# Joining two program blocks of a decoder layer, and reordering the first and last tiles of its feed-forward

## The diff under test

The q, k, v block and the attention block become one block, each engine going on from one to the other by semaphores. In it, head 0 of the first group is scored after the last k unit and head 1 between the two v tiles, with their lowest values and exponents; heads 2 and 3 come after the v tiles. At the start TensorE first does 20 small matmuls on a spare bank, and the rope tables are turned after the fourth unit and not ahead of the first. The first feed-forward tile is turned and split behind the last tiles of the cross attention, and of its first rows' statistics the second is measured later. The last feed-forward tile is projected chunk by chunk (gates and A first), and its expert product, sum, statistics and store are done in pieces.

```diff
+        sb("totals_place", [P, 3 * GQ * TPB + 2 * P])
...
+        state.update(qkv_made=made, qkv_summed=summed, qkv_copied=copied, qkv_stored=stored, qkv_rest=rest)
...
-            pe.wait_ge(made, 6)
-            pe.wait_ge(cs_spread, 2)
-            for n in range(2):
-                for t in range(TPB):
-                    last = nc.tensor.transpose(ps[:, 6 + n, t * P:(t + 1) * P], raw[:, n, t * P:(t + 1) * P], ident[:])
-                last.then_inc(table_turned, 1)
+            pe.wait_ge(made, 8)
+            keep_busy(nc, c, pe, ps[:, 5, :], KEEP_START)
             for k in range(KD):
                 pe.wait_ge(x0_split, k + 1)
                 for u in range(NB8):
                     if u % 4 == 0:
                         pe.wait_ge(w_split, 2 * k + 1 + u // 4)
+                    if k == 0 and u == 4:
+                        pe.wait_ge(cs_spread, 2)
+                        for n in range(2):
+                            for t in range(TPB):
+                                last = nc.tensor.transpose(ps[:, 6 + n, t * P:(t + 1) * P], raw[:, n, t * P:(t + 1) * P], ident[:])
+                            last.then_inc(table_turned, 1)
                     if k == 0 and u == 6:
...
+                if b == B - 1 and u >= NQK - 1 and u < NU - 1:
+                    if u == NQK - 1:
+                        pe.wait_ge(copied, len(units) - 4)
+                    state["score_head"](pe, u - NQK + 1)
...
+                    if b == B - 1 and u == NQK:
+                        state["raise_head"](act, 1)
...
-                if 1 <= u <= NQK:
+                if 1 <= u < NQK:
...
+                if b == B - 1 and u == NQK - 1:
+                    state["raise_head"](act, 0)
+                if u == NQK - 1:
+                    round_qk(r)
...
+                    if n == 0:
+                        spread_tables()
...
+                if b == B - 1 and u == NQK - 1:
+                    state["lowest_head"](dve, 0)
...
+KEEP_START = 20
+
+
+def keep_busy(nc, c, pe, bank, times):
+
+    for _ in range(times):
+        nc.tensor.matmul(bank[:, 0:2 * P], c.identb[:], c.maskb[:], start=True, stop=True)
...
+        def score_head(pe, j):
+            for u in range(UNITS):
+                score_by(pe)(0, 0, 0, j, u, first=True)
...
-            for j in range(GQ):
-                for u in range(UNITS):
-                    score(0, 0, 0, j, u, first=True)
-            for part in range(2):
-                turn_p(0, 0, part, first=True)
+            score_head(pe, 2)
+            pe.wait_ge(state["qkv_copied"], B * (NKV + 4) - 1)
+            turn_p(0, 0, 0, first=True)
+            score_head(pe, 3)
+            turn_p(0, 0, 1, first=True)
+            pe.wait_ge(state["qkv_copied"], B * (NKV + 4))
...
+        def raise_head(act, j):
+            for u in range(UNITS):
+                exponent_by(act)(0, j, u)
...
+            raise_head(act, 2)
             act.wait_ge(zeroed, 3)
             stage_v_hi(0, first=True)
-            for j in range(GQ - 1):
-                for u in range(UNITS):
-                    exponent(0, j, u)
...
+        def lowest_head(dve, j):
+            for u in range(UNITS):
+                lowest_by(dve)(0, j, u)
...
-            for j in range(GQ):
-                for u in range(UNITS):
-                    find_lowest(0, j, u)
-                if j:
-                    invert(0, j - 1)
+            for j in range(1, GQ):
+                lowest_head(dve, j)
+                invert(0, j - 1)
...
+            pool.wait_ge(state["qkv_summed"], (B - 1) * (NKV + 4))
+            pool.wait_ge(state["qkv_rest"], B * (NKV + 2))
+            for stored in state["qkv_stored"]:
+                pool.wait_ge(stored, 16 * B * (NKV + 2))
             nc.gpsimd.memset(v_pad[:].bitcast(F32), 0.0).then_inc(zeroed, 1)
...
+            def turn_next(r):
+                pe.wait_ge(raw_rows["normed"][0], 1)
+                pe.wait_ge(s_copied[r], XPAIRS * HALVES + CR)
+                for k in range(TPB):
+                    last = nc.tensor.transpose(s_ps[r][:, k * P:(k + 1) * P], raw_rows["x"][:, 0, (4 * r + k) * P:(4 * r + k + 1) * P], c.ident[:])
+                last.then_inc(ahead["x_turned"][0], 1)
...
+                    elif t in AHEAD:
+                        turn_next(AHEAD.index(t))
...
-                    if last and hf:
-                        for s in range(2):
-                            root_rows(act, raw_rows, c.eps, 0, s)
                     if not last:
                         split_g(n + 1, 0)
                         split_g(n + 1, 1)
                     split_p(n, 0)
+                    if last and hf:
+                        for s in range(2):
+                            root_rows(act, raw_rows, c.eps, 0, s)
...
+                    for r in range(2):
+                        act.wait_ge(ahead["x_turned"][0], r + 1 + CR)
+                        nc.scalar.copy(next_rows(0, r), s_ps[r][:]).then_inc(ahead["x_hi"][0], 1)
...
-                        if last and hf:
+                        if last and hf and b == 0:
...
+                    if last and hf:
+                        measure_rows(dve, raw_rows, 0, 1)
...
+                    elif t - 1 in AHEAD:
+                        r = AHEAD.index(t - 1)
+                        dve.wait_ge(ahead["x_hi"][0], r + 1)
+                        nc.vector.tensor_tensor(next_rows(1, r), s_ps[r][:], next_rows(0, r), ALU.subtract).then_inc(ahead["x_split"][0], 1)
...
+            sp.wait_ge(finished[1], NT // 2 + 1)
+            sp.dma_start(out[(NT - 1) * P:NT * P, D // 2:D], z[:, 1, D // 2:D]).then_inc(stored[1], 16)
...
+            def project_chunk(i, s, j, k):
+                at, wide = FCH[j]
+                for n, (hx, hw_) in enumerate(SPLIT3):
+                    last = nc.tensor.matmul(ps[:, s, j, 0:wide], xT[hx][:, s, k, :], w[hw_][:, k, at:at + wide],
+                                            start=(k == 0 and n == 0), stop=(j == 0 and k == KD - 1 and n == 2))
+                if j == 0 and k == KD - 1:
+                    last.then_inc(summed[s], 1)
+
+            def last_step(i, s):
+                pe.wait_ge(x_split[s], 2 * i + 2)
+                pe.wait_ge(added[s], i + CR)
+                for j in range(len(FCH)):
+                    for k in range(KD):
+                        project_chunk(i, s, j, k)
+                        if j == 0 and k == LAST_TURN:
+                            turn_h(*after(i, s, -1))
+                        if j == 1 and k == 0:
+                            experts(*after(i, s, -1))
+
             def step(i, s, left=2):
 
+                if not left:
+                    return last_step(i, s)
...
-            for r in range(2):
-                turn_x(0, 0, r)
+            def last_experts(i, s):
+                pe.wait_ge(h_split[s], i + 1)
+                for j, (at, wide) in list(enumerate(FCH))[1:] + [(0, FCH[0])]:
+                    for n, (hh, hb) in enumerate(SPLIT3):
+                        if j:
+                            last = nc.tensor.matmul(ps[:, s, j, 0:wide], hwT[hh][:, s, :], eb[hb][:, at - BASE0:at - BASE0 + wide], start=False, stop=n == 2)
+                        else:
+                            last = nc.tensor.matmul(h_ps[:, P:P + FQ], hwT[hh][:, s, :], eb[hb][:, 0:FQ], start=n == 0, stop=n == 2)
+                    last.then_inc(pieces, 1)
+
             tiles(pe, step)
             turn_h(NT // 2 - 1, 1)
-            experts(NT // 2 - 1, 1)
...
-            store(NT // 2 - 1, 1)
-            for s in range(2):
-                act.wait_ge(stored[s], 16 * NT // 2 + 16)
+            act.wait_ge(finished[1], NT // 2)
+            act.dma_start(out[(NT - 1) * P:NT * P, 0:D // 2], z[:, 1, 0:D // 2]).then_inc(stored[1], 16)
...
+                if first(i, s):
+                    dve.wait_ge(e_hi, 1)
+                    nc.vector.tensor_tensor(eb[1][:], eb_raw[:], eb[0][:], ALU.subtract).then_inc(e_split, 1)
...
+            def last_tile(i, s):
+                split_h(i, s)
+                dve.wait_ge(x_based[s], i + 1 + CR)
+                dve.wait_ge(stored[s], 16 * i + 16)
+                nc.vector.tensor_tensor(y[:, s, 0:FQ], ps[:, s, 0, BASE0:FC0], x_b[:, s, 0:FQ], ALU.add).then_inc(based[s], 1)
+                for j, (at, wide) in list(enumerate(FCH))[1:]:
+                    o = slice(at - BASE0, at - BASE0 + wide)
+                    dve.wait_ge(pieces, j)
+                    nc.vector.tensor_tensor(y[:, s, o], ps[:, s, j, 0:wide], x_b[:, s, o], ALU.add).then_inc(based[s], 1)
+                dve.wait_ge(based[s], i + 3)
+                nc.vector.bn_stats(stats[:, s, 1, :], y[:, s, BANK:D])
+                dve.wait_ge(pieces, 3)
+                nc.vector.tensor_tensor(y[:, s, 0:FQ], h_ps[:, P:P + FQ], y[:, s, 0:FQ], ALU.add).then_inc(added[s], 1)
+                dve.wait_ge(added[s], i + 1 + CR)
+                nc.vector.bn_stats(stats[:, s, 0, :], y[:, s, 0:BANK]).then_inc(measured[s], 1)
```

(127 more changed lines are left out.)

4 lines of the change are left out of this document (1 added, 3 removed).

## The program it belongs to

```python
x = layernorm(x + attn(x))                 # x [4, 512, 1024] f32
x = layernorm(x + cross(x, ctx))           # ctx [4, 64, 1024]
x = layernorm(x + ffn(x))
attn : q, k, v = x @ Wq, x @ Wk, x @ Wv    # 32 query heads, 8 key/value heads of 32; q, k turned by rope
       softmax(q k^T / sqrt(32), causal) v, joined over the heads, @ Wo
cross: q = x @ Wq + bq (32 heads of 128), k, v = split(ctx @ Wkv + bkv) (8 heads)
       softmax(q k^T / sqrt(128)) v, joined, @ Wo + bo
ffn  : base = x @ W_base.T + b_base                               # 1024 -> 1024
       gates = softmax(x @ W_gate.T)                              # 8 experts
       weights = relu(gates - sigmoid(x @ W_thr.T + b_thr) / 8), divided by their sum (1 if 0)
       h = x @ A^T (8 experts x rank 16);  out = base + 2 * sum_e weights_e * (h_e @ B_e^T)
```

## The kernel as it stood

| | |
|---|---|
| median of 3 runs | 2242.57 us (2242.05 to 2242.99) |
| the profiled execution, its span | 2244.41 us, 2242.6 us |
| TensorE (PE) busy | 2186.7 us, 98% |
| VectorE (DVE), ScalarE (ACT), GpSimd (POOL) busy | 1652.7, 1096.3, 969.8 us |
| granted TensorE clock, 275 to 290 us | 0.55 of full |
| the same, 1970 to 1990 us and 2230 to 2243 us | 0.83, 0.50 |
| the same, 200 to 270 us and 2200 to 2220 us | 1.00, 1.00 |

### Its profile

One profiled execution on the slowest core, in us unless ns is written; L12 is line 12 of the kernel. 1 busy time (PEld: TensorE's weight loads), 2 busy tenths in 40 slices (PEclk: granted clock), 3 DMA queues, 4 the chain that ended last, 5 costly groups with the idle time before them and its releaser, 6 DMA issues. The chain is left out here.

```text
span 2242.6 us, 39284 instructions
## 1 busy us (share of the span) xinstructions
PE 2186.7 (98%) x12424; PEld 1888.3 (84%) x12424; DVE 1652.7 (74%) x2955; ACT 1096.3 (49%) x2426; POOL 969.8 (43%) x1098
## 2 busy tenths in 40 slices
PE   8999999999999899999999999989999999999997
PEld 7888778888888788988888888878888888889997
DVE  5765499999999644547777777777778777876665
ACT  4211199999999300354444433444444444344342
POOL 4454278888888766312222222212222222232221
PEclk9999999999999999999999999999999999999998
DMA  5444245444444263731222212263112221221111
GB/s 195 146 140 127 95 123 147 120 109 109 110 112 102 95 237 147 260 121 71 75 75 75 75 56 75 75 223 115 61 70 75 75 75 60 80 104 65 75 66 47
DMA packets 132796, 239.06 MB, mean 107 GB/s; under 512 B 49409, under 2 KB 58625, under 8 KB 132737
## 3 DMA queue, kind: packets, MB, share of 16 engines
q1 hardware_dynamic: 126400, 215.22, 30.8%
q10 hardware_dynamic: 6336, 23.07, 2.6%
HBM read 164.82 MB, written 52.43 MB: 97 GB/s over the span
## 5 line engine op out<-in xcount | busy, mean ns | idle before, releaser
L674 POOL TENSOR_TENSOR probs<-probs,share 128x128 f32<-128x128 f32 (+3 forms) x512 | 355.1, 723 | 70.0 <-DVE share L632 70.0
L1394 DVE TENSOR_TENSOR acc<-o_ps,acc 128x512 f32<-128x512 f32 x504 | 334.3, 687 | 59.1 <-PE o_ps L1228 56.0
L1470 POOL TENSOR_TENSOR xp<-xp,xshare 128x512 f32<-128x512 f32 x64 | 66.9, 1045 | 676.2 <-DVE xshare L1383 676.2
L1302 ACT CAST uh<-gu_ps 64x512 fp32r<-64x512 f32 x256 | 149.2, 583 | 288.9 <-PE gu_ps L1188 285.7
L570 ACT ACTIVATE probs<-sc,low 128x128 f32<-128x128 f32 (+3 forms) x512 | 286.3, 606 | 0.0
L1369 DVE TENSOR_TENSOR ul<-gu_ps,uh 64x512 fp32r<-64x512 f32 x256 | 176.3, 689 | 69.7 <-ACT uh L1302 67.9
L636 DVE TENSOR_TENSOR pTl<-tp,pTh 128x512 fp32r<-128x512 f32 (+1 forms) x256 | 209.2, 817 | 8.4 <-ACT pTh L575 2.7
L1228 PE MATMUL o_ps<-uh,xpTh 128*128 128x512 f32 x504 | 205.9, 409 | 2.3 <-DVE acc L1394 2.3
L1198 PE MATMUL s_ps<-x1Th,gh 128*128 128x512 f32 x512 | 203.0, 396 | 2.3 <-DVE x1Tl L1400 2.3
L1198 PE MATMUL s_ps<-x1Th,gl 128*128 128x512 f32 x512 | 200.0, 391 | 0.0
L1198 PE MATMUL s_ps<-x1Tl,gh 128*128 128x512 f32 x512 | 199.4, 389 | 0.0
(11 more groups left out here) (230 smaller groups left out, 5491.8 us busy)
## 6 DMA issues: line engine op xcount, KB each, us to landing
wq_raw<-in_wqT_dram SPq DMA_DIRECT2D x32, 1024.0 KB, 4.9
xwo_raw<-in_xa_wo_dram SPq DMA_DIRECT2D x32, 1024.0 KB, 4.9
qT<-qs SPq DMA_DIRECT2D x384, 64.0 KB, 1.8
x_raw<-in_xT_dram SPq DMA_DIRECT2D x32, 256.0 KB, 3.1
qs<-qk_hi SPq DMA_DIRECT2D x32, 256.0 KB, 2.0
qs<-qk_lo SPq DMA_DIRECT2D x32, 256.0 KB, 2.0
rest<-both SPq DMA_DIRECT2D x64, 128.0 KB, 2.2
attended<-both SPq DMA_DIRECT2D x64, 128.0 KB, 2.3
```

The costliest lines, as they stand in the source:

```text
L674: nc.gpsimd.tensor_tensor(s, s, share[:, j, q:q + 1].to_broadcast([P, PW[q]]), ALU.mult).then_inc(shared, 1)
L1394: nc.vector.tensor_tensor(a, sum_bank(n, t, j), a, ALU.add).then_inc(added[j], 1)
```

## A guess before measuring

TensorE, busy 98% of the span, was taken to bound the kernel, so only seams where it stands still or runs at the low clock could pay: 8 + 1.3 + 3.5 + 6 = 18.8 us, giving 2224 us, range 2218 to 2231.

## Timing with the edit

The edit saved 0.85% of the run time.

The changed kernel took 2224.3 us (median of 4 runs, 2222.38 to 2224.4), the kernel before 2242.78 us (2242.05 to 2244.11): a ratio of 0.9915, with a 95% interval of 0.9898 to 0.9932, or 18.5 us less. The forecast was 2224 us.

The account below looks back on a forecast made before the run.

Parts of the forecast that it names:

- The seam: Between projection and attention: heads 0 and 1 between v tiles, 8 to 9 us left after v, 2.4 ahead; gain 8 us.
- The start: First projection, waiting until 9.09, begins about 2 us earlier without the tables ahead, which come in the middle; gain 1.3 us.
- The first feed-forward tile: Last cross-attention sums to first feed-forward projection, 4.9 us: turning and splitting move ahead, VectorE takes two 0.69 us splits; gain 3.5 us.
- The last tile: At the tail: gates' chain of 3.33 us under the projection, faster expert product in pieces, store about 6 us earlier.
- The case of a slower kernel: Attention loop: joined block and moved buffers cost 0.8 us in each of 32 groups, 26 us lost, 2249 us; slower 0.02.

## Looking back

### Why the prediction was right, and where one of its terms was not

**The cause.** The kernel spends 98% of its time with TensorE busy, and the 18.5 us come from three places where TensorE stood still and then ran at half its clock. Put back one at a time, the seam between q, k, v and attention costs 8.2 us, the order of the last feed-forward tile 6.4 us, and the turn of the first feed-forward tile 2.9 us. That is 17.5 us of 18.5. The 1.0 us left is not assigned: the start and the scatter of the runs (1.5 to 4.4 us between the four runs of a kernel) can hold it.

**The seam (forecast 8 us; measured 8.2).** The prediction held that heads scored between the v tiles hide their exponents behind v matmuls and that what is left after v takes 8 to 9 us. From the end of v to the first mix the trace shows 7.8 us (276.03 to 283.83) where it was 19.2, and heads 0 and 1 took 1.07 us each ahead of it (forecast 2.4 together). It also held that the shares of head 0 are ready as v ends; they were not. Head 0's exponents ended at 268.9 us and the reciprocals of their sums at 271.9, but GpSimd first waited for a store of k to land, cleared buffers from 272.98 on (1.59 us for the largest) and worked on the shares from 275.04 for 2.75 us; TensorE stood 0.81 us for them and then 1.66 us for VectorE's part of the split. With the seam as two blocks again the kernel took 2232.5 us, and with one block but all heads after v 2227.94 us, so by the medians 3.6 us of the seam are the interleaving, and 4.6 us are the dropped end of the block. That end was costly since by the program the block closes only when every store has landed: in the kernel before the last v matmul ended at 273.66 us, the last v stores were issued up to 275.10,

```profile
274.10 1.00 SPq L133 DMA_DIRECT2D vs<-v_rows  x2
```

the last of them landed at 277.26, and the next instruction of TensorE began 0.69 us later, at 277.95. With the two blocks put back it is the same: landed at 277.65, begun at 278.34.

**The start (forecast 1.3 us; in the traces about 0.2).** This is the step that failed: "it can begin about 2 us earlier, but the tables come in the middle: 1.3 us". The projection did begin 1.19 us earlier (7.90 against 9.09), not 2. The eight turns then took 0.79 us of TensorE's time (10.90 to 11.69) and a wait of 0.46 us for the second slice's weights took the rest, so the second slice started at 15.15 us against 15.21. ScalarE explains the wait: it copies the tables before it rounds the next slice, and now begins to copy them at 11.53 and not at 8.63. Before:

```profile
8.63 0.59 ACT L261 COPY rope_t<-qkv_ps 128x512 f32<-128x512 f32 x1 [1.50 <-PE qkv_ps L213]
15.21 0.39 PE L206 MATMUL qkv_ps<-xTh,wqkvh 128*128 128x512 f32 x1
```

The bound moved to another engine when TensorE's own start moved. With the old start put back the kernel took 2226.77 us (2224.22 to 2228.64), which would allow up to 2.5 us; its trace, of the fastest of these runs, shows 0.47 us there. The three slower runs are not traced; their mean granted clock was 0.996, 0.996 and 0.995, against 0.998 in the traced one. Whether the start has a part in that stays open.

**The first feed-forward tile (forecast 3.5 us; measured 2.9).** The prediction let VectorE's two extra splits of 0.69 us eat into 4.9 us. They do: VectorE ends 0.6 us after its last sum with the second split (1968.47 us), and the projection follows 0.56 us later. The turns and splits moved ahead cost about 0.5 us there: the last sum ends at 1967.87 us, and at 1967.08 with the part put back, in an execution that was 0.2 us ahead since the start. What the sum didn't name is the clock. Between the trace with the part put back and the changed kernel's lie 4.2 us, of which 2.5 are the earlier projection and 1.7 the clock behind it; the medians show 2.9 in all. So the forecast of 3.5 counted one cause of two, and that it came near is partly luck. The second group of three matmuls of the kernel before, 1.13 us after the first:

```profile
1983.73 1.17 PE L1589 MATMUL ffn_ps<-wfl,x2Th 128*128 128x394 f32 x3
```

Before, and with the part put back, four or five groups of three matmuls took 0.96 us or more each at the low clock, against 0.53; the changed kernel's profile has none, after one standstill of 1.89 us in place of three that come to 3.9.

**The last tile (forecast 6 us; measured 6.4).** All three parts that were added up (the gates' chain, the faster expert product, the pieces) were on the path. With the old tile the 3.3 us wait, a second wait of 1.39 us and the half clock were back, and the kernel took 2230.68 us. Its trace against the changed kernel's puts 3.3 us at the wait for the gates' chain, 0.9 at the turn of the weights and their split (1.83 us against 0.95), 1.25 at the expert product (2.93 against 1.68) and 0.9 between its end and the last store (4.80 against 3.86), which is 6.4 together.

**The other side.** The case of a slower kernel, 0.8 us more in each of 32 groups of the attention loop, did not come: the loop and its fill take 457.7 us after and 457.9 us before, so the moved buffers and the joined block changed nothing in it.

**The total.** 2224 was forecast and 2224.3 measured, but that close a hit is partly luck. The start was forecast 1.1 us too large (by the traces) and the first feed-forward tile 0.6, the seam and the tail together 0.6 too small, and 0.8 us of the 18.5 are in none of the four measured terms.

### What to carry to other kernels

In a kernel whose main engine is nearly always busy, look for the places where it stands still for a few microseconds: there the wait and the low clock behind it are both to be had, and they add up without touching the loops. A block's end also waits for stores that nobody needs yet; joining the blocks pays for that (4.6 us here), and starting the next stage's long chain (scores, exponents, shares) between the last tiles of the old stage pays nearly as much again (3.6 us). Before a first instruction is moved earlier, follow its neighbours' engines: here the tables' copies on ScalarE moved later by as much, and the gain was gone within one slice.

### What the runs showed of the hardware

The granted clock of TensorE is not settled by the program alone. In the last step of the cross attention the changed kernel and five of the kernels with a part put back (all but the one with the old place of the statistics) have the same waits (two for VectorE of 1.3 us together, one for GpSimd of 0.9 us). In four of the six the clock stayed up; it fell in the one with the seam as two blocks and in the one with the old last tile. The windows of 1945 to 1970 us are these, of the changed kernel first, and then of the kernel with two blocks. Each has the length, the busy times of TensorE, its weight loads, VectorE, ScalarE and GpSimd, the granted clock, the busy share of the DMA engines and GB/s. In the second kernel the same work stands 9 us later, so only the clock is to be compared:

```profile
1945.00:1970.00 25.00, 20.93 (x101) 16.57 (x100) 23.59 (x43) 14.99 (x19) 12.37 (x9) 1.00 0.50 192
```

```profile
1945.00:1970.00 25.00, 22.79 (x100) 18.08 (x99) 22.45 (x44) 13.23 (x19) 6.98 (x7) 0.93 0.49 191
```

In the second the clock fell to its lower level, 1.2 GHz, about 1 us after the last wait (matmuls of 0.63 us, 0.43 us apart, and not 0.23), and stayed there from 1965.3 to 1968.7 us. From the last product of the values with the output weights to the first feed-forward projection the kernel with two blocks took 25.9 us (1954.0 to 1979.9), as did the one with the old last tile (1944.8 to 1970.7), but the changed one 24.3 (1944.7 to 1969.0), and the one with the old start 24.4 (1946.6 to 1971.0). These 1.6 us could be most of why the changed kernel's profiled execution has a span of 2220.6 us and its other three 2222.5 to 2222.7. That the clock fell there in those three is not shown: only one execution is traced, and the mean granted clock (0.997 in the traced one; 0.997, 0.997 and 0.996 in the others) doesn't decide it. The Trainium skill, "TensorE: Matmul & The Clock Gate", section "What's actually happening", says that what watches the activity runs freely and does not start with the kernel, so that the moment of a change varies from run to run. By that, the same code may or may not be slowed, and the traces agree.

The small matmuls at the start did not do what their place suggests either. In the changed kernel's profile they ran at the low clock, from 3.80 to about 7.9 us, and in the kernel with two blocks the first three projections after them still took 0.78, 0.63 and 0.63 us, about 1.4 us at the low clock (7.90 to 9.32); in the changed kernel's profile the clock rose with the first one (0.62, then 0.40). In the kernel with the old last tile it had risen before the 20 were through: they gave way to the first projection at 7.47 us and not at 7.90, and it ran at full clock (0.47, then 0.39). So the rise came anywhere from before 7.47 to about 9.3 us in executions of the same start, which is more than the start was worth in the traces. No kernel without the 20 matmuls and with the rest of the new start was run, so what they are worth by themselves is not shown.
